# Router logits from uncentred residual rows and centred weights

## What was changed

The third layer norm in the loop is removed: its statistics, its root on POOL and its normalization. PE transposes the residual rows x2 themselves, and the logits use weights from which the column means have been taken once, in step 3: PE multiplies the weights with a matrix filled with 1/256 (`router_means`, slot 9), DVE subtracts (`center_router`, slot 12). With the norm gone three pieces of the sequence move: the transposes and their copy from slot 15 to slot 14 (on PE behind `self_values(2)`), the logits from slot 17 to 16 (behind `project_q(i + 1, 1)`), `route` from slot 18 to 17 (behind `subtract_high`).

```diff
@@ tiles
-        rz = during_attention("rz", [P, NT, C])
         rzT = during_attention("rzT", [P, KC, T])
-        rstats = during_attention("rstats", [P, NT, 6])
-        rmv = during_attention("rmv", [P, NT, 2])
-        rrstd = during_attention("rrstd", [P, NT])
         wr_sb = during_attention("wr_sb", [P, KC, E])
+        wr_centered = during_attention("wr_centered", [P, KC, E])
+        mean_of = during_attention("mean_of", [P, P])
-        bias_row = rz[0:1].rearrange("p t c -> p (t c)")
+        bias_row = y[0:1].rearrange("p t c -> p (t c)")
@@ PE
-                        last = pe.matmul(psum[:, 6, t * E:(t + 1) * E], rzT[:, kc, t * P:(t + 1) * P], wr_sb[:, kc, :], start=(kc == 0), stop=(kc == KC - 1))
+                        last = pe.matmul(psum[:, 6, t * E:(t + 1) * E], rzT[:, kc, t * P:(t + 1) * P], wr_centered[:, kc, :], start=(kc == 0), stop=(kc == KC - 1))
+            def router_means():
+                pe.wait_ge(czT_copied.sem, czT_copied.value(1))
+                for kc in range(KC):
+                    last = pe.matmul(psum[:, 6, 0:E], mean_of[:], wr_sb[:, kc, :], start=(kc == 0), stop=(kc == KC - 1))
+                last.then_inc(router_mean, 1)
+                if i == 4:
+                    pe.wait_ge(router_centered, KC)
+                    if n == 9 and i == 3:
+                        router_means()
-                    if n == 15 and runs(i, 4):
-                        turn_z(i - 4, 6, rz, ln3_step, rzT_made)
+                    if n == 14 and runs(i, 4):
+                        turn_z(i - 4, 6, x2[:, par], x2_made, rzT_made)
-                    if n == 17 and runs(i, 4):
+                    if n == 16 and runs(i, 4):
                         logits(i)
@@ DVE
+            constant(dve.memset(mean_of[:], 1.0 / C))
-                dve.wait_ge(x2_made.sem, x2_made.value(b))
-                ln_statistics(b, x2[:, q, :, 0:C], rstats, rmv, ln3_step)
-            def ln3_normalize(i, par):
-                ...
-                ln_normalize(b, x2[:, q, :, 0:C], rz, rmv, ln3_step, rrstd, ln3_rstd)
+            def center_router():
+                dve.wait_ge(router_mean, 1)
+                for kc in range(KC):
+                    dve.tensor_tensor(wr_centered[:, kc, :], wr_sb[:, kc, :], psum[:, 6, 0:E], ALU.subtract).then_inc(router_centered, 1)
-                    if n == 14 and runs(i, 4):
-                        ln3_normalize(i, par)
+                    if n == 12 and i == 3:
+                        center_router()
-                    if n == 18 and runs(i, 4):
+                    if n == 17 and runs(i, 4):
                         route(i, par)
@@ POOL
-                if runs(i, 4):
-                    root(i - 4, ln3_step, rmv, rrstd, ln3_rstd, LN_EPS)
```

More of the change, by code:

```diff
@@ L319, in decoder_kernel @@
         rank_made = signal("rank_made", 1)
-        ln3_step = signal("ln3_step", 3 * NT)
-        ln3_rstd = signal("ln3_rstd", 2)
+        router_mean = semaphore("router_mean")
+        router_centered = semaphore("router_centered")
         route_step = signal("route_step", 5)
@@ L327, in decoder_kernel @@
         consts_ready = semaphore("consts_ready")
-        VECTOR_CONSTS = 9
+        VECTOR_CONSTS = 10
         gpsimd_consts = semaphore("gpsimd_consts")
@@ L591, in _ @@
             sp.wait_ge(kc_step.sem, kc_step.value(B - 1))
-            sp.wait_ge(ln3_rstd.sem, ln3_rstd.value(B - 1))
             for par in range(2):
@@ L986, in _ @@
             pe.wait_ge(kc_step.sem, kc_step.value(B - 1))
-            pe.wait_ge(ln3_rstd.sem, ln3_rstd.value(B - 1))
             for par in range(2):
@@ L1191, in _ @@
             act.wait_ge(kc_step.sem, kc_step.value(B - 1))
-            act.wait_ge(ln3_rstd.sem, ln3_rstd.value(B - 1))
             for par in range(2):
@@ L1380, in residual_2 @@
                 dve.tensor_scalar(x2[:, q, :, C], x2[:, q, :, C], 2.0 * T, None, ALU.add).then_inc(number_made.sem, 1)
-                dve.wait_ge(x2_made.sem, x2_made.value(b))
-                ln_statistics(b, x2[:, q, :, 0:C], rstats, rmv, ln3_step)
-            def ln3_normalize(i, par):
-                b, q = i - 4, par
-                if begun(b - 1):
-                    dve.wait_ge(rzT_made.sem, rzT_made.value(b - 1))
-                ln_normalize(b, x2[:, q, :, 0:C], rz, rmv, ln3_step, rrstd, ln3_rstd)
+            def center_router():
+                dve.wait_ge(router_mean, 1)
+                for kc in range(KC):
+                    dve.tensor_tensor(wr_centered[:, kc, :], wr_sb[:, kc, :], psum[:, 6, 0:E], ALU.subtract).then_inc(router_centered, 1)
             def route(i, par):
@@ L1547, in _ @@
             dve.wait_ge(kc_step.sem, kc_step.value(B - 1))
-            dve.wait_ge(ln3_rstd.sem, ln3_rstd.value(B - 1))
             for par in range(2):
@@ L1783, in _ @@
             pool.wait_ge(kc_step.sem, kc_step.value(B - 1))
-            pool.wait_ge(ln3_rstd.sem, ln3_rstd.value(B - 1))
             for par in range(2):
```

## The program it belongs to

```
x = x + L0_ffn_ref(layernorm(x), W_router, ...)
# inside
logits = x @ W_router            # x is the normalized row, [tokens, 256] @ [256, 4]
expert_idx = argmax(logits)
```

## The kernel as it stood

| | |
|---|---|
| time, median of 3 executions | 3156.6 us (3154.33 to 3157.33) |
| profiled execution, its span (no other time of it is given) | 3158.4 us |
| PE matmul, PE weight load, busy | 3032.7 us, 2401.3 us |
| DVE, ACT, POOL, busy | 2541.0 us, 1750.2 us, 1262.1 us |
| attention loop ends, expert part begins | about 2337 us |

### One profiled run, no edit

How to read it: one execution, slowest core, us unless ns; L and a number is a source line. 1 busy time by engine, 2 the same in 40 slices (tenths; PEclk the granted TensorE clock), 3 DMA queues, 4 the chain that set the end, 5 groups by cost and what they waited for, 6 DMA issues and landing times.

```text
span 3158.4 us, 76256 instructions
## 1 busy us (share of the span) xinstructions
PE 3032.7 (96%) x26624; PEld 2401.3 (76%) x26624; DVE 2541.0 (80%) x6901; ACT 1750.2 (55%) x3317; POOL 1262.1 (40%) x1785
## 2 busy tenths in 40 slices
PE   5999999999999999999999999999859999999998
PEld 3667777777777777777777777777539999999998
DVE  4778888888888888888888888888648888888877
ACT  2556666666666656666665666665524454544544
POOL 3333343334333333433333343333314554545554
PEclk8999999999999999999999999999969999999999
DMA  5765565556555655655665565555223334334353
GB/s 92 115 119 104 107 118 109 102 112 118 109 101 115 115 105 107 121 111 99 115 115 107 104 115 114 103 107 106 65 99 140 137 123 148 134 136 141 123 177 132
DMA packets 323388, 364.65 MB, mean 115 GB/s; under 512 B 61886, under 2 KB 289470, under 8 KB 323008
## 3 DMA queue, kind: packets, MB, share of 16 engines
q1 hardware_dynamic: 309616, 325.63, 47.9%
q0 software_dynamic: 12576, 33.64, 3.3%
q10 hardware_dynamic: 816, 0.53, 0.1%
HBM read 146.45 MB, written 44.11 MB: 60 GB/s over the span
## 4 chain that ended last, share of the span: by engine, by line
PE 70%; DVE 13%; POOL 8%; issue 7%; DMA 1%; SPq 1%; ACT 0%; POOLq 0%; DVEq 0%; ACTq 0%
PE psum L665 13%; PE psum L1034 11%; PE psum L1018 10%; PE psum L660 7%; PE psum L764 5%; POOL rows_dram L1680 4%; PE psum L718 3%; PE psum L715 3%; PE psum L751 3%; PE psum L742 3%; DVE negmax L1270 3%; PE psum L709 2%; PE psum L868 2%; PE psum L748 2%; PE psum L766 2%
## 5 line engine op out<-in xcount | busy, mean ns | idle before, releaser
L1087 ACT ACTIVATE PA<-psum 128x512 f32<-128x512 f32 x512 | 305.7, 597 | 333.3 <-PE psum L751 329.3
L1270 DVE TENSOR_REDUCE negmax<-psum 128x2 f32<-128x512 f32 x512 | 344.3, 684 | 105.8 <-PE psum L718 95.6
L1206 ACT ACTIVATE hT_high<-psum,b_sb 128x512 fp32r<-128x512 f32 (+1 forms) x304 | 197.8, 651 | 401.1 <-PE psum L1018 385.1
L1093 ACT ACTIVATE PC<-psum 120x512 f32<-120x512 f32 x512 | 302.4, 593 | 175.2 <-PE psum L844 174.4
L1275 DVE TENSOR_REDUCE cnegmax<-psum 128x4 f32<-128x480 f32 x512 | 318.7, 643 | 13.3 <-PE psum L830 12.7
L1034 PE MATMUL psum<-wo_high,hT_low 128*128 128x256 f32 x1072 | 307.6, 287 | 2.6 <-DVE hT_low L1582 2.6
L1034 PE MATMUL psum<-wo_high,hT_high 128*128 128x256 f32 x1072 | 304.0, 284 | 0.0
L1034 PE MATMUL psum<-wo_low,hT_high 128*128 128x256 f32 x1072 | 304.0, 284 | 0.0
L1582 DVE TENSOR_TENSOR hT_low<-hT,hT_high 128x512 fp32r<-128x512 f32 (+1 forms) x304 | 259.4, 876 | 47.4 <-ACT hT L1207 47.2
L1267 DVE TENSOR_REDUCE negmax<-psum 128x4 f32<-128x512 f32 x256 | 176.9, 691 | 148.9 <-PE psum L718 141.9
L665 PE MATMUL psum<-zT,wqk_sb 128*128 128x256 f32 x1024 | 265.0, 381 | 3.0 <-DVE q_rest L1293 2.2
(11 more groups left out here) (235 smaller groups left out, 8369.3 us busy)
## 6 DMA issues: line engine op xcount, KB each, us to landing
QP<-q_parts SPq DMA_DIRECT2D x384, 128.0 KB
KP<-k_parts SPq DMA_DIRECT2D x384, 128.0 KB, 4.6
QC<-cq_parts SPq DMA_DIRECT2D x384, 128.0 KB, 3.8
w_high<-w_high_dram SPq DMA_DIRECT2D x38, 1024.0 KB
w_low<-w_low_dram SPq DMA_DIRECT2D x38, 1024.0 KB
x_in<-in_x SPq DMA_DIRECT2D x64, 256.0 KB, 5.3
x_res<-in_x SPq DMA_DIRECT2D x64, 256.0 KB, 5.5
x<-x SPq DMA_DIRECT2D x64, 256.0 KB, 5.3
```

The lines of the kernel that those rows point to most:

```text
L1087: act.activation(dst, psum[:, ST_BANKS[n % 2], :], ACT.Exp, scale=D ** -0.5).then_inc(exp_done.sem, 1)
L1093: act.activation(PC[0:M, 2 * n:2 * n + 2, :].rearrange("p h n -> p (h n)"), psum[0:M, ST_BANKS[n % 2], :], ACT.Exp, scale=D ** -0.5).then_ ...
L1270: dve.tensor_reduce(negmax[:, 1, h:h + 2], bank.rearrange("p (h k) -> p h k", h=2), AX_X, ALU.max).then_inc(max_done.sem, 1)
```

## Expected

A step was taken to cost a DVE and POOL stretch of 11.5 us plus a PE stretch of 22.9. The terms -2.4 - 10.0 + 0.6 = -11.8 us gave 3145 us, range 3126 to 3157.

## Measured

New time over old: 0.9936, so faster.

| | before | after |
|---|---|---|
| median | 3156.35 us (3150.66 to 3188.52, 14 executions) | 3136.22 us (3131.60 to 3141.07, 14 executions) |
| profiled execution, span | 3158.4 us | 3138.8 us |

The ratio is 0.9936, with a 95% interval of 0.9923 to 0.9948: 20.1 us less, where 11.8 were forecast (3145), inside the range of 3126 to 3157.

What follows compares the result with a forecast made beforehand.

Steps and rivals of the forecast that it cites:

- The norm on DVE: Slots 12 to 14, DVE: removing 2.0 us of norm work a step gains nothing, being covered by PE's work.
- g: Slot 15, PE: half of a 0.20 us weight-load wait behind the norm's statistics goes, 0.10 us.
- Transposes and copy: Slot 15 to 14: same instructions, on PE only trading places with scores whose maxima have slack; nothing.
- Logits to slot 16: PE slot 16, DVE slot 17: held-back scores against a shorter DVE stretch, -0.04 us a step, ends -0.26 and +0.46.
- c: Cost of the logits on PE in their new place ahead of slot 17's scores: 0.99 us, ends 0.87 and 1.39.
- times 59: -2.4: Full steps: -0.04 us a step taken over 59 steps gives -2.4 us, ends -15 and +27.
- Rival 3: PE slots 16 and 17, DVE slot 17: held-back scores lengthen DVE's stretch, +0.46 us a step, 3174 us; chance 0.12.
- The end of the loop: Last five steps: PE's 13.5 us of waits for normalized rows mostly go, 10.0 us gained, ends 13.5 and 6.
- Added, once: Step 3 and start: four small matmuls, two subtractions and one fill cost 0.6 us, ends 0 and 1.5.
- Rival 1: Whole loop: DVE is the bound, so 2.00 us come off each of 59 steps; 3029 us, chance 0.04.
- rival 4: Row numbers stay where they are and transfers set the loop's end: 0 to -5 us, 3154; chance 0.14.
- Rival 2: End of the loop, 2281 to 2296 us: PE's clock holds at full level, worth 5 us, 3140 us; chance 0.12.

Runs made afterwards that it cites:

- e2: Changed kernel with the norm's statistics, root and normalization back at their old places on DVE and POOL, result unused; 3137.94 us, ratio 0.9936.
- e1: Changed kernel, norm gone, but transposes, copy, logits and route all put back in their old slots; 3144.52 us, ratio 0.9963.
- e6: Changed kernel with logits back in slot 17 and route in slot 18, transposes and copy staying in slot 14; 3144.95 us, ratio 0.9958.
- e5: Changed kernel with route alone back in slot 18, logits staying in slot 16; 3138.04 us, ratio 0.9941.
- e3: Changed kernel with the third norm and the old slots for the last five sequences only; 3148.53 us, ratio 0.9977.
- e9: Changed kernel with 18 unused matmuls of 512 columns in each of the last three steps, ahead of PE's waits; 3125.78 us, ratio 0.9898.
- e4: Changed kernel with the third norm and the old slots for the first 59 sequences only; 3141.92 us, ratio 0.9950.
- e8: Kernel before the change, with DVE's value bias addition moved ahead of the second normalization; 3149.30 us, ratio 0.9971.
- e10: Changed kernel with e9's unused matmuls and the value bias addition moved ahead of the second normalization; 3121.39 us, ratio 0.9885.
- e12: e10 with the first half of DVE's split made by a scalar_tensor_tensor instead of a tensor_scalar; 3122.80 us, ratio 0.9895.

## Afterwards

### Why the prediction was right, and which of its terms were off

The sign, the places and the mechanism came as forecast: the norm's DVE work is worth nothing in the full steps, the moves nearly cancel there, and PE's wait for the normalized rows goes at the end. The sizes did not: the sum was 11.8 where 20.1 came, with both gains too small. That the wide range held it is no proof of the sum. Term by term:

*The norm on DVE, nothing.* Right, and shown by e2. The exception g = 0.10 was wrong. The wait of 0.20 us doesn't belong to the norm: e1 has no norm, and the same scores wait there as before, and its shortest stretch from cz to the maxima of slot 17 is 20.44 us, against 20.43.

```profile
1007.30 0.11 PEld L712 LDWEIGHTS psum<-KP,QP 96*128 96x128 bf16 x2 [0.20 <-issue]
```

*Transposes and copy, nothing.* Nearly right. The transposes take over this wait in slot 14 (+0.16) and the scores of slot 15 lose it (0.22 us in the chain in place of 0.33); e6, which differs from e1 in this move alone, has 20.48 us in place of 20.44.

*Logits to slot 16.* The structure held: a delay of the scores less what the DVE stretch loses. Its terms: c measured 0.79, not 0.99, and outside even the lower end of 0.87, since the 0.99 held the wait of 0.20 us that stays behind `self_values(3)` and doesn't move with the logits. The maxima of slot 17 come 0.86 later: 0.04 from the transposes (e6 against e1) and 0.81 from the logits (21.29 against 20.48, e5 against e6). The stretch behind is 0.89 shorter where 0.94 was forecast, since the split takes 0.49 us in place of 0.43. So the shortest step became 0.05 shorter, 0.04 forecast, but c and g were both off and largely cancelled: this agreement is luck in part.

The step that failed is "times 59: -2.4". The mean step is 0.12 us shorter (34.80 to 34.68). From the first row numbers to the 59th it takes 2016.3 to 2017.6 us in the five profiled kernels with logits in slot 16 and no other edit of the full steps (after, e2, e3, e5, e9), and 2022.9 to 2024.3 in the four with them in slot 17 (before, e1, e4, e6). The groups are apart by 6.5 us, of which 0.05 x 58 = 3 are explained by the shortest step. The waits ahead of slot 8 don't tell the groups apart (43.2 to 46.2 and 44.0 to 47.4 us from 200 to 2150 us, PE and its weight loads). Summed over the steps, the stretches from the second residual to the row numbers, those of the moved pieces, are 3.0 to 5.4 us shorter in the kernel after than in the four; the rest lies ahead of them, in stretches whose sums overlap between the groups, and its cause stays open.

*Rival 3, held-back scores,* failed by its price: it needed c - g above 1.09, and the delay was 0.86 in all.

*The end of the loop, 10.0.* By step, forecast from the earlier trace rows and measured as the differences above:

```
                      forecast              measured
fifth and fourth last 1.6 (all their waits) 1.95 + 1.65
third last            3.43 - 0.7 - 1.4      1.29
second last           4.39 - 0.7            4.36
last                  4.07 - 0.7            4.56
sum                   10.0                  13.8
```

In the third-last step the reason is right: the cross scores wait for the landing of the cross maxima. The number is luck. The wait of 3.43 us in the earlier trace rows begins at 2277.45, when the addition (2276.85 to 2277.53) is all but done, so the 0.7 taken off for it there was counted twice; the prediction's own reading of the rows is 1.9. The landing then came 4.0 us behind its issue (near 2266.1 to 2270.1), not 3.5. From the addition to the cross scores it is 4.94 us before and 3.58 after, 1.36 less. Kernel after, timeline:

```profile
2265.55 1.19 SPq L525 DMA_DIRECT2D QC<-cmxT  x2
...
2266.57 0.68 DVE L1386 TENSOR_TENSOR x<-psum,x 128x512 f32<-128x512 f32 x1
...
2270.15 0.68 PE L841 MATMUL psum<-QC,KCx 99*120 99x512 bf16 x1 [2.18 <-DMA QC<-cmxT]
```

In the last step the term was the wait alone, and in this pair of executions the clock came on top. Kernel before:

```profile
2327.20 0.69 DVE L1379 TENSOR_TENSOR x<-psum,x 128x512 f32<-128x512 f32 x1 [5.05 <-PE psum L665]
...
2331.24 1.11 PE L660 MATMUL psum<-consts_sb,rz 128*128 128x128 f32 x4 [4.07 <-DVE rz L1252]
...
2333.04 1.87 PE L868 MATMUL psum<-wr_sb,rzT 128*128 128x4 f32 x8 [0.69 <-ACT rzT L1051]
2334.94 0.17 DVE L1398 TENSOR_REDUCE greatest<-psum 128x2 f32<-128x8 f32 x1 [3.76 <-PE psum L868]
```

and after:

```profile
2311.27 0.69 DVE L1386 TENSOR_TENSOR x<-psum,x 128x512 f32<-128x512 f32 x1 [5.06 <-PE psum L662]
...
2312.02 0.66 PE L657 MATMUL psum<-consts_sb,x 128*128 128x128 f32 x4 [0.79 <-DVE x L1386]
...
2313.36 1.05 PE L865 MATMUL psum<-wr_centered,rzT 128*128 128x4 f32 x8 [0.69 <-ACT rzT L1058]
2314.45 0.17 DVE L1403 TENSOR_REDUCE greatest<-psum 128x2 f32<-128x8 f32 x1 [2.42 <-PE psum L865]
```

From the addition to the first of the route: 7.74 us before, 3.18 after, 4.56 less. 4.07 - 0.79 = 3.28 of it is the wait; 0.46 is the transposes (to ACT's copy 1.15 and 0.69) and 0.81 the logits (1.90 and 1.09), the same instructions at 1.2 and at 2.4 GHz. With the norm PE had stood idle for 4 us ahead of them. In the second-last step the transposes go from 1.12 to 0.66 us and the logits from 1.87 to 1.44. This part isn't certain from one execution to the next: in the last step the transposes take 1.11 to 1.12 us in all three profiled kernels with the norm there (before, e3, e8), and the logits 1.87; but they do so too in e1, e2, e4 and e6, where nothing waits for it, and the stretch takes 4.45 us there in place of 3.18. In the fifth- and fourth-last steps the forecast took the waits of the earlier trace rows alone, 1.6 us, and 3.6 came. Up to 1 us of that goes with route's slot rather than the logits': the fifth-last step takes 32.9 to 33.0 us in e1, e5 and e6, with route in slot 18, and 31.2 to 32.6 in the kernel after, e2, e4 and e9, with route in slot 17. The rest of it I didn't follow. The second-last differs by 2.3 us between two executions with the same code there (26.78 before, 24.48 in e3), so single steps of it shouldn't be read closer than that; e3's 12.3 us by the medians is the figure to trust.

*Added, once, 0.6.* The first row numbers come 0.4 us later (176.99 and 177.42), but in the profiled kernels they lie anywhere from 175.2 to 178.8, whether these pieces are in them or not. So this term isn't shown; nothing speaks against it.

*The expert part, not in the sum,* took 0.9 us more, and I don't know why.

*Rival 1* (DVE is the bound) is refuted by e2, *rival 4* (0 to -5 us) by the interval, which gives 16 to 24 us less. *Rival 2*, the clock, was judged by one window, the third step from the end, and there it failed as said: 0.52 after, from 2270 to 2284. But its mechanism worked two steps later in this execution, on shorter pieces, for 0.46 + 0.81 in the last step; and e9 shows that the clock of these steps is worth 10 us more when PE's pauses are filled.

The signs of being right that were listed all came: no rows for rz, 3.9 us of waits, none behind slot 17, 34.26 from logits to logits, PE's waits for x2 of 1.6 us in the last five steps in place of 13.5 (kernel after, waits, 2200 to 2320 us), and route between `subtract_high` and the maxima of slot 18:

```profile
PE psum L657 <- DVE x L1386: 1.6, 2, 0.8
```

### What to carry to other kernels

In a software pipeline, ask of a piece of work which wait ends last in its part of the cycle. 2 us of DVE work a step, on an engine 80% busy, were worth nothing that can be told in 59 steps and some 12 us in the last five (e1, e3), where PE's work no longer covers them. A piece that is only moved has a new price in its new place: ask which part of its old row was a wait that belongs to the place and not to the piece. And look at the granted clock where a pipeline drains: a wait there can cost more than its length.

### What was not expected of the hardware

- The same eight matmuls of 4 columns take 0.79 us behind the projections and 0.98 behind `self_values`, at the full clock (e1 against the kernel after); four transposes take 0.59 behind `self_values` and 0.44 behind another turn. In both cases the difference goes with a wait of 0.20 us of the first weight load behind `self_values`. What that load waits for the profile doesn't name.
- 18 unused matmuls in each of the last three steps raise the granted clock of the following stretches from 0.50 to 1.00 and take 10.4 us off the program (e9). The Trainium skill, "TensorE: Matmul & The Clock Gate", section "What's actually happening", ties the clock to recent activity; the windows agree.
- DVE's split of 128x32 elements, 0.18 us alone, takes 0.43 to 0.50 beside POOL's `make_low`, in either form, and ends 0.03 to 0.05 us behind it.

The fastest version is e10: the change, the value bias first, and the extra matmuls, 3121.39 us, 35 us under the kernel before; e12, the same with the other form of the split, has 3122.80.
